# Selective scan of the last unit: its decays in PSUM in runs of 512, the initial state added to the first drive, and more of its elementwise products on GpSimd

### Which function is being tuned?

```python
x = x + 0.5 * ffn(_layernorm(x), Wg, bg, W1, b1, W2, b2, gamma, beta)
x = x + mamba(_layernorm(x), in_proj_w, conv_w, conv_b, x_proj_w, dt_proj_w, dt_bias, A_log, D_param, out_proj_w)
x = x + 0.5 * ffn(_layernorm(x), Wg, bg, W1, b1, W2, b2, gamma, beta)

def ffn(x, ...):                       # 8 experts, D = 128, DFF = 512
    cw = top2_of_softmax(x @ Wg + bg)  # (tokens, 8), two of them not zero
    out = sum(cw[:, e:e+1] * (gelu(x @ W1[e] + b1[e]) @ W2[e] + b2[e]) for e in range(8))
    return layernorm(out) * gamma + beta

def mamba(h, ...):                     # D_INNER = 256, D_STATE = 16, float32
    x, z = split(h @ in_proj_w)
    x = silu(causal_conv4(x) + conv_b)
    dt_low, B, C = split(x @ x_proj_w)
    dt = softplus(dt_low @ dt_proj_w + dt_bias)
    # for each token t: state (256, 16)
    #   state = exp(dt_t * A) * state + dt_t * B_t * x_t
    #   y_t   = sum over the 16 states of state * C_t
    y = y + D_param * x
    return (y * silu(z)) @ out_proj_w
```

### What does the change do?

The own unit's decays no longer lie in three SBUF buffers of 1032 elements. They are written as runs of 512 elements into the four PSUM banks that the FFN uses (`work`), the last four of the sixteen into SBUF tiles of the softplus. The lanes lose their extra element: element 0 of each lane's decay is zeroed once (`zero`), and the state that enters, times the decay of the first token (`opening`, `open`), is added to element 0 of the drive ahead of each quarter's scan. Each scan becomes two instructions of 512. Both halves' sums over states share one PSUM bank, and the second FFN cycles over five banks, the four `work` banks and the freed one. VectorE's own drives read dt * x from a PSUM copy that ScalarE makes (`keep_dtu`). GpSimd makes four of the eight own drives instead of one, and six of the eight products with C, which VectorE made before. The buffers of loaded B and C rows go from five to eight. The orders of all engines are changed in many places.

```diff
-BC = 5
-DECAYS = 3
+BC = 8
+LATE = 4
...
-in_x 3, heat 5, x_proj 3, dt_proj 3, heat 6, in_z, heat 7, heat 8, heat 9, heat 10, ysum 0 0, ysum 0 1, ysum 0 2,
-ysum 0 3, out_proj 0, ysum 1 0, turn_x 4, w1 4 0 0, w1 4 0 1, w1 4 0 2, w1 4 0 3, w1 4 1 0, w1 4 1 1, w1 4 1 2, w1 4
-1 3, w1 4 2 0, logits 2, w1 4 2 1, w1 4 2 2, w1 4 2 3, w1 4 3 0, w1 4 3 1, w1 4 3 2, w1 4 3 3, w1 4 4 0, w1 4 4 1,
-w1 4 4 2, w2 4 0, ysum 1 1, ysum 1 2, w1 4 4 3, ysum 1 3, w2 4 1, turn_cw 4, out_proj 1, base 4, w2 4 2, w2 4 3, w2
...
+in_x 3, heat 5, heat 7, heat 6, x_proj 3, dt_proj 3, in_z, heat 8, ysum 0 0, ysum 0 1, ysum 0 2, ysum 0 3, heat 9,
+out_proj 0, turn_x 4, w1 4 0 0, w1 4 0 1, w1 4 0 2, w1 4 1 0, w1 4 0 3, w1 4 1 1, logits 2, w1 4 1 2, w1 4 2 0, w1 4
+2 1, ysum 1 0, w1 4 1 3, w1 4 3 0, w1 4 2 2, w1 4 2 3, ysum 1 1, w1 4 3 1, w1 4 3 2, w1 4 4 0, w1 4 3 3, turn_cw 4,
+w2 4 0, base 4, w1 4 4 1, w1 4 4 2, w2 4 1, w1 4 5 0, ysum 1 2, w1 4 5 1, w1 4 4 3, w2 4 3, w1 4 6 0, w2 4 2, ysum 1
+3, w1 4 5 2, w1 4 5 3, w1 4 6 1, w1 4 7 0, out_proj 1, w1 4 6 2, w1 4 6 3, w1 4 7 1, w2 4 4, w1 4 7 2, w1 4 7 3,
...
-fold 2 11, squares 3, fold 2 12, z_silu, fold 2 13, fold 2 14, fold 2 15, decay 0 2, decay 0 1, decay 0 0, decay 0
-3, decay 1 0, scale_u, decay 1 3, decay 1 1, decay 1 2, turn_x 4, w1 4 0 0, w1 4 0 1, w1 4 0 2, w1 4 0 3, w1 4 1 0,
...
+11, squares 3, fold 2 12, z_silu, fold 2 13, fold 2 14, fold 2 15, keep_dtu, open, decay 0 0, decay 0 1, scale_u,
+decay 0 3, decay 0 2, decay 1 0, decay 1 1, decay 1 3, decay 1 2, turn_x 4, w1 4 0 0, w1 4 0 1, w1 4 0 2, w1 4 1 0,
...
-2, fold 2 9, drive 2 5, join 1, fold 2 10, ratio 3, dt_read 3, fold 2 11, softplus 3, fold 2 12, z_silu, fold 2 13,
-fold 2 14, drive 3 1, fold 2 15, drive 3 0, drive 4 1, join 2, drive 4 2, scan 0 2, scan 0 1, carry 2, scan 0 0,
-carry 1, carry 0, drive 4 0, seen 0 0, drive 3 3, seen 0 1, seen 0 2, scan 0 3, carry 3, seen 0 3, scan 1 0, y_gate
-0, seen 1 0, m_add 0, pre_norm 2, pre_apply 2, scan 1 1, scan 1 2, drive 4 3, seen 1 2, seen 1 1, scan 1 3,
-route_top 2, seen 1 3, route_rest 2, y_gate 1, m_add 1, gate 4 0, pre_norm 3, gate 4 1, gate 4 2, pre_apply 3, gate
...
+2, fold 2 9, drive 2 5, fold 2 10, dt_read 3, ratio 3, join 1, fold 2 11, softplus 3, opening, fold 2 12, fold 2 13,
+z_silu, fold 2 14, zero, fold 2 15, drive 3 1, drive 3 0, join 2, scan 0 0, carry 0, scan 0 1, carry 1, scan 0 2,
+carry 2, scan 0 3, carry 3, seen 0 3, drive 4 2, drive 4 3, y_gate 0, m_add 0, pre_norm 2, scan 1 0, pre_apply 2,
+scan 1 1, route_top 2, route_rest 2, scan 1 2, gate 4 0, scan 1 3, gate 4 1, seen 1 3, gate 4 2, gate 4 3, y_gate 1,
+m_add 1, pre_norm 3, gate 4 4, pre_apply 3, gate 4 5, route_top 3, gate 4 6, route_rest 3, gate 4 7, out_norm 4,
...
-pre_norm 0, pre_norm 1, beta 0, beta 1, out_norm 0, m_norm 0, drive 0 1, out_norm 1, m_norm 1, drive 1 2, drive 1 7,
-out_norm 2, m_norm 2, drive 2 6, drive 2 7, out_norm 3, m_norm 3, drive 3 2, pre_norm 2, pre_norm 3, beta 2, beta 3,
-out_norm 4, out_norm 5""",
+pre_norm 0, pre_norm 1, beta 0, out_norm 0, m_norm 0, drive 0 1, beta 1, out_norm 1, m_norm 1, drive 1 2, drive 1 7,
+out_norm 2, m_norm 2, drive 2 6, drive 2 7, out_norm 3, m_norm 3, drive 3 2, drive 4 0, drive 3 3, seen 0 0, seen 0
+1, seen 0 2, drive 4 1, pre_norm 2, seen 1 0, seen 1 1, beta 2, seen 1 2, pre_norm 3, out_norm 4, beta 3, out_norm 5""",
...
-    RUN = 4 * W + 8
+    RUN = 4 * W
...
+    BANK, BEFORE = {}, {}
+    for step in USES:
+        f, used = step[1], sum((a[1] >= FFN1) == (step[1] >= FFN1) for a in BANK)
+        choice = range(WB) if f < FFN1 else (WB, 0, 1, 2, 3)
+        BANK[step] = choice[used % len(choice)]
+        earlier = [a for a in BANK if BANK[a] == BANK[step] and a != step]
+        BEFORE[step] = earlier[-1] if earlier else None
+
+    RUN_BANK, RUN_BEFORE = {}, {}
+    for run_ in RUNS:
+        at = len(RUN_BANK)
+        RUN_BANK[run_] = at % WB if at < len(RUNS) - LATE else at + LATE
+        earlier = [a for a in RUN_BANK if RUN_BANK[a] == RUN_BANK[run_] and a != run_]
+        RUN_BEFORE[run_] = earlier[-1] if earlier else None
...
+        sp_all = sb("sp_all", [P, LATE, H, W])
+        tanh_x, sp_r, sp_b, sp_c = (sp_all[:, i] for i in range(LATE))
...
-            return run_.rearrange("p (n h t) -> p n h t", h=H, t=P + 1)
+            return run_.rearrange("p (n h t) -> p n h t", h=H, t=P)
 
         def drive_run(k, q):
             return drive[:, QUARTERS * k + q, :]
 
-        def decay_run(k, q):
-            return decay[:, DECAY.index(("decay", k, q)) % DECAYS, :]
+        def decay_bank(k, q, part_):
+            if RUN_BANK[k, q, part_] < WB:
+                return work[RUN_BANK[k, q, part_]]
+            return flat(sp_all[:, RUN_BANK[k, q, part_] - len(RUNS)])
...
+        work_all = ctx.enter_context(nc.psum_tensor("work", [P, WB, 4 * P], F32))
...
+        work = [work_all[:, i, :] for i in range(WB)] + [p_y[1][:, :]]
+        dtu_bank = p_pre[:, 0:H * W].rearrange("p (h t) -> p h t", h=H)
+        carry_col = part[:, 0]
+
+        def y_half(k):
+            return p_y[0][:, H * P * k:H * P * k + H * P]
...
-                dst = lanes(drive_run(k, i))[:, :, :, 1:P + 1]
+                dst = lanes(drive_run(k, i))
                 x = dtu_own[:, :, P * k:P * k + P]
+                if ops is nc.vector:
+                    eng.wait_ge(dtu_copied, 1)
+                    x = dtu_bank[:, :, P * k:P * k + P]
                 b = loaded_part("load_b", OWN, i)[:, :, P * k:P * k + P]
...
-                    v.tensor_tensor(columns_at(0, 0), flat(faded[:, r]), flat(part[:, r]), ALU.add).then_inc(joined, 1)
+                    v.tensor_tensor(faded[:, r], faded[:, r], part[:, r], ALU.add).then_inc(joined, 1)
+                    dve.wait_ge(joined, 2 * r)
+                    dve.wait_ge(opened, 1)
+                    v.tensor_tensor(faded[:, r], faded[:, r], first[:, 0], ALU.mult).then_inc(joined, 1)
+
+            def zero():
+
+                dve.wait_ge(gate_done, gates_done(FFN1 - 1, E - 1))
+                lanes_ = work_all[:, :, :].rearrange("p b (l t) -> p (b l) t", t=P)
+                v.memset(lanes_[:, :, 0:1], 0.0).then_inc(zeroed, 1)
+                dve.wait_ge(sp, softplus_done(OWN))
+                lanes_ = sp_all[:, :, :, :].rearrange("p b h (l t) -> p (b h l) t", t=P)
+                v.memset(lanes_[:, :, 0:1], 0.0).then_inc(zeroed, 1)
+
+            def opening_():
+
+                dve.wait_ge(sp, softplus_done(OWN))
+                dve.wait_ge(a_made, 2)
+                for k in range(2):
+                    t = dt_own[:, :, P * k:P * k + 1].rearrange("p (a h) t -> p a (h t)", a=1).to_broadcast([P, NS, H])
+                    last = v.tensor_tensor(first[:, k], a_neg[:, :, :].rearrange("p h n -> p n h"), t, ALU.mult)
+                last.then_inc(opening, 1)
 
             def scan(k, q):
-                dve.wait_ge(decay_made, nth("act", "decay", k, q))
+                states = slice(4 * q, 4 * q + 4)
                 dve.wait_ge(*driven(OWN + k, q))
                 if k == 0:
-                    dve.wait_ge(joined, 2 * (OWN - 1))
+                    dve.wait_ge(joined, 2 * (OWN - 1) + 1)
+                    given = faded[:, OWN - 1, states]
                 else:
                     dve.wait_ge(carried, nth("dve", "carry", q))
-                x = drive_run(k, q)
-                v.tensor_tensor_scan(x, decay_run(k, q), x, 0.0, ALU.mult, ALU.add).then_inc(scanned, 1)
+                    given = carry_col[:, states]
+                starts = columns_at(k, 0, q, 1)
+                v.tensor_tensor(starts, starts, flat(given), ALU.add).then_inc(entered, 1)
+                dve.wait_ge(entered, nth("dve", "scan", k, q))
+                for part_ in range(2):
+                    dve.wait_ge(decay_made, decays_done(k, q, part_))
+                    x = drive_run(k, q)[:, 4 * P * part_:4 * P * part_ + 4 * P]
+                    v.tensor_tensor_scan(x, decay_bank(k, q, part_), x, 0.0, ALU.mult, ALU.add).then_inc(scanned, 1)
 
             def carry(q):
-                dve.wait_ge(scanned, nth("dve", "scan", 0, q))
-                dve.wait_ge(folded, folds_of(OWN - 1, 2 * (QUARTERS + q) + 1))
-                v.tensor_copy(columns_at(1, 0, q, 1), columns_at(0, P, q, 1)).then_inc(carried, 1)
+                dve.wait_ge(scanned, scans_done(0, q, 1))
+                dve.wait_ge(opened, 1)
+                dve.wait_ge(joined, 2 * (OWN - 1))
+                states = slice(4 * q, 4 * q + 4)
+                v.tensor_tensor(flat(carry_col[:, states]), columns_at(0, P - 1, q, 1), flat(first[:, 1, states]),
+                                ALU.mult).then_inc(carried, 1)
...
             def decay_(k, q):
-                at = DECAY.index(("decay", k, q))
                 act.wait_ge(sp, softplus_done(OWN))
-                if at >= DECAYS:
-                    act.wait_ge(scanned, nth("dve", "scan", *DECAY[at - DECAYS][1:]))
-                for n in range(4):
```

(90 more changed lines are left out.)

119 lines of the change are left out of this document (53 added, 66 removed).

### What did one profiled run look like?

The page is one execution under the profiler, slowest core; times in us unless marked ns, Lnnn a source line. Parts: engine busy times, 40 slices in busy tenths (PEclk is TensorE's granted clock), DMA queues, the critical chain, the costliest instruction groups (busy, mean ns, idle before and its releaser), DMA issues. The chain is left out here.

```text
span 260.9 us, 4679 instructions; the slowest of 8 cores (257.5 to 260.9 us)
## 1 busy us (share of the span) xinstructions
PE 218.0 (84%) x1497; PEld 191.9 (74%) x1497; DVE 197.3 (76%) x578; ACT 191.5 (73%) x454; POOL 39.2 (15%) x59
## 2 busy tenths in 40 slices
PE   7699999999979998698698977767209978999992
PEld 7699999989869896597598876343002858899992
DVE  1768855425998878699959999898999989965412
ACT  2695695559898898995898997469799269619660
POOL 2002031100400110065400028200300010020101
PEclk9999999999997999999689999995555899999998
DMA  5998300004400000640000550005722200000000
GB/s 137 243 257 217 69 1 0 3 5 154 170 1 3 1 3 5 166 160 0 0 1 3 168 160 3 0 1 87 323 63 102 76 0 3 1 0 4 10 3 10
DMA packets 11796, 17.03 MB, mean 65 GB/s; under 512 B 1806, under 2 KB 7932, under 8 KB 11772
## 3 DMA queue, kind: packets, MB, share of 16 engines
q1 hardware_dynamic: 11580, 16.45, 21.5%
q10 hardware_dynamic: 192, 0.28, 0.3%
HBM read 16.47 MB, written 0.26 MB: 64 GB/s over the span
## 5 line engine op out<-in xcount | busy, mean ns | idle before, releaser
L966 ACT ACTIVATE hid<-work,cols 128x256 f32<-128x256 f32 (+1 forms) x192 | 69.7, 447 | 18.9 <-PE work L1079 12.6
L1160 PE MATMUL work<-w,hid 128*128 128x128 f32 x640 | 78.1, 277 | 0.7 <-DVE acc L724 0.6
L1160 PEld LDWEIGHTS work<-w,hid 128*128 128x128 f32 x640 | 74.3, 192 | 2.9 <-DVE acc L724 1.2
L1077 PE MATMUL work<-x_hi,w_hi 128*128 128x256 f32 x128 | 42.6, 333 | 11.0 <-ACT hid L966 7.6
L1033 ACT ACTIVATE p_y<-after,a_neg 128x256 f32<-128x256 f32 x96 | 40.7, 465 | 13.3 <-DVE drive L854 12.9
L724 DVE SCALAR_TENSOR_TENSOR acc<-work,cw,acc 128x128 f32<-128x128 f32 x80 | 24.7, 344 | 17.9 <-PE work L1160 16.3
L1078 PE MATMUL work<-x_lo,w_hi 128*128 128x256 f32 x128 | 37.8, 295 | 0.0
L1079 PE MATMUL work<-x_hi,w_lo 128*128 128x256 f32 x128 | 37.7, 295 | 0.0
L854 DVE SCALAR_TENSOR_TENSOR drive<-p_y,drive 128x256 f32<-128x256 f32 x96 | 35.7, 416 | 2.1 <-ACT p_y L1033 2.0
L1077 PEld LDWEIGHTS work<-x_hi,w_hi 128*128 128x128 f32 x128 | 26.1, 204 | 14.7 <-ACT hid L966 8.1
L443 POOL TENSOR_TENSOR drive<-dtu,bc 128x512 f32<-128x512 f32 x10 | 17.7, 1798 | 65.9 <-DVE dtu L833 40.8
(11 more groups left out here) (156 smaller groups left out, 305.9 us busy)
## 6 DMA issues: line engine op xcount, KB each, us to landing
bc<-bc_scratch SPq DMA_DIRECT2D x20, 512.0 KB, 7.2
w<-in_L_ffn_W SPq DMA_DIRECT2D x8, 256.0 KB, 7.6
w1f<-in_L_ffn_W SPq DMA_DIRECT2D x7, 256.0 KB, 5.7
drive<-in_L_attn_conv_w SPq DMA_DIRECT2D x1, 512.0 KB, 8.4
xs<-in_tokens SPq DMA_DIRECT2D x1, 384.0 KB, 7.1
w1f<-in_L_ffn_W ACTq DMA_DIRECT2D x1, 256.0 KB, 3.7
drive<-in_L_attn_in_proj_w SPq DMA_DIRECT2D x1, 256.0 KB, 6.0
xs<-in_tokens SPq DMA_DIRECT2D x1, 128.0 KB, 3.9
```

The costliest lines, as they stand in the source:

```text
L966: s.activation(hid_part(f, e, m), bank(("w1", f, e, m))[:, 0:P * PASSES[f][1]], ACT.Gelu, bias=b1_col[:, e * M + m:e * M + m + 1]).then_in ...
L1077: t_.matmul(dst, hi_w, hi_x, start=first, stop=False)
L1160: last = t_.matmul(bank(step)[:, j * D:j * D + D], hid_part(f, e, m)[:, j * P:j * P + P], w2[:, e, m, :], start=m == 0, stop=m == M - 1)
```

### What were the times without the change?

| | |
|---|---|
| time, median of 3 runs | 261.08 us (260.2 to 262.02) |
| the profiled execution, slowest core's span | 260.9 us |
| spans of the 8 cores in it | 257.5 to 260.9 us |
| busy share: PE, DVE, ACT, POOL | 84%, 76%, 73%, 15% |
| DVE busy in 190 to 200, 200 to 210, 210 to 220, 220 to 230 us | 9.97, 9.88, 8.93, 9.28 us |
| PE busy in 190 to 200, 230 to 240, 240 to 250 us | 4.22, 10.00, 9.88 us |
| POOL busy in 190 to 210 us | 0.00 us |
| ACT decays of the own unit, 64 of 128 elements | 19.2 us, 6.5 us idle ahead of them on a scan |
| GpSimd half drives (128x512), all 10 of them | mean 1798 ns |
| granted PE clock 180 to 200, 200 to 210, 210 to 250 us | 0.50, 0.79, 1.00 |

### What did the forecast say?

VectorE, over nine tenths busy, was taken to bound the kernel until the second half's gate, TensorE after it. 261.1 - 2.5 (gate earlier) - 2.5 (less behind it) = 256 us, 251.5 to 260.5 in eight cases of ten.

### What happened to the run time?

Change in run time: +2.9%.

The kernel after takes 269.24 us (268.88 to 270.06, 4 runs) beside 261.55 us for the kernel before: ratio 1.0287, 95% interval 1.024 to 1.0335. It is slower by 7.7 us; 256 us was forecast. In some executions of any of these kernels the cores of one die show a lower granted clock and the time is some per cent longer; times and ratios compared here are of the executions without that.

A forecast was written before the change was run, and what follows sets the result against it.

The forecast's parts named there:

- the sum: Whole kernel: 261.1 us, less 2.5 for the earlier second gate, less 2.5 for work behind it, gives 256 us.
- New waits: Ahead of the second gate: about 2.5 of VectorE's 5 us lost on GpSimd's products, decays waiting for a bank's scan, and routing.
- VectorE loses 10.2 us of drives and products and gains about 5: Own unit: three drives and six products leave VectorE, 10.2 us; additions, extra scan instructions, zeroing and waits leave some 5.
- GpSimd takes 2.5 us a piece and is in time for the first gate: Own unit: nine GpSimd pieces of about 2.5 us; its first-half chain ends near 206 us, in time.
- the second gate moves from 229.4 to 227 us: Second half's output gate: comes at about 227 instead of 229.4 us, after about 2.5 us lost in waits.
- Behind the gate 3.6 us of TensorE's work is gone, 1.1 us comes back: After the second gate: seven first-layer and two second-layer blocks moved ahead, 3.6 us; 1.1 returns waiting for norm and transpose.
- The way to be slower: GpSimd and VectorE slow each other: Own unit: GpSimd pieces 3.6 us, VectorE stretched, second gate at 234 us, kernel 264 us; slower had chance 0.07.
- the additions among them at 0.35 us each: VectorE at the lanes' start: eight additions with their wait, 0.35 us each, 2.8 us in all.

### Why was the prediction wrong?

The kernel was forecast at 256 us and took 269.24 us, 7.7 us more than before instead of 5 us less. Two steps of the sum failed. New waits were put at 2.5 us: between the two output gates alone VectorE stood idle for 8.2 us, against 1.0 us before. And the sum had no term for VectorE's instructions being held by GpSimd, which took 7.1 us on the slowest core.

**The main cause of the slowdown: VectorE stood still while GpSimd worked.** VectorE's instructions with two SBUF operands that met a GpSimd instruction could not finish before that one ended: an addition of 8 elements took 2.33 us beside a GpSimd product of 2.37 us, and 0.16 us elsewhere. With only operands of these small operations moved to PSUM, and the same work on GpSimd, the ratio to the kernel before fell from 1.0287 (1.024 to 1.0335) to 1.0151 (1.0057 to 1.0244), about half of the slowdown. The span of the median core fell from 266.0 to 259.0 and 259.8 us in two runs, beside 255.8 to 259.1 us for the kernel before on the same chip. The one of these operations whose two inputs stayed in SBUF, a product of 32 elements, was still held in that run where it met a whole half drive of GpSimd: 1.28 and 1.32 us on two cores, 0.19 to 0.23 us on the others. The Trainium skill, "SBUF — State Buffer", section "Who interferes with whom", states this: a VectorE instruction with two SBUF inputs contends with a GpSimd instruction that reads SBUF, one with at most one SBUF input (outside the two-port modes) does not, and the shared ports are an exclusive lock. The trace agrees: 0.20 us with a PSUM operand, 1.18 us without for the same 32 elements.

**A second cause, smaller: late rows of B.** The change issues a load of C's rows second of eight, among B's, and lets all eight be in flight. GpSimd's first own drive began 4.2 us behind the start of dt * x (median core) instead of 0.8 us, and VectorE waited 2.4 us on the slowest core, 0 to 2.0 us on the others. With B's rows loaded first the first scan began 2.8 us earlier; the ratio was 1.0225 (1.0136 to 1.0313), not clear of the 1.0287. The two gains overlap: the first scan began 2.7 us earlier with the small operands in PSUM, and 4.6 us earlier with both and further edits.

**Why the forecast gain did not come either: open in part.** With both causes mended, three idle products for the clock, and normalisation and logits moved ahead, the ratio was still 1.0096 (1.0053 to 1.0138). From the first scan to the end the median core took 68.9 us against 68.0 us before, though VectorE's work had shrunk. TensorE's busy time behind the first gate had not: it was 42.7 us before, and at a lower clock 44.5 us after the change and 43.5 us with the small operands in PSUM. From the end of the second quarter's scan in the second half, at 212.4 us on one core, it had no gap until the second output projection at 231.0 us. This points to TensorE's backlog as the bound, but no run shows it. Giving TensorE that half's first sums ahead of this scan, at the price of 1.2 us more for VectorE, shortened the stretch from first scan to end by 0.9 us; but its clock between the gates was then 1.00 on seven cores instead of 0.93, and the one core that still had 0.93 took 69.1 us, no less than the 68.5 to 68.9 us of the cores with 0.93 without that step.

A part of the loss between the gates is the clock's. In this stretch it was 1.00 before the change and 0.82 or 0.88 after it (0.61 and 0.64 from 217 to 226 us on the slowest core). Cores of one execution differ in it: after the change the three with 0.88 took 27.4 to 27.6 us from gate to gate, the five with 0.82 took 27.8 to 28.9 us; with both causes mended a core with 0.88 took 27.4 us and those with 0.93 about 26.1 us; with TensorE's first sums moved forward as well, 23.9 us at 0.93 and 22.8 us at 1.00. From these differences I estimate that the clock accounts for 3 to 4.5 us of the 10 us by which this stretch grew; no run changed it alone. Waits for PSUM banks that still held decays are a further part; sparing TensorE these waits by other banks, which brought waits of their own, saved 0.9 us.

Point by point:

- *VectorE loses 10.2 us of drives and products and gains about 5.* Right as a count of work. Wrong as a time: in the slowest core 7.1 us of VectorE's busy time was being held, and the sum had nothing for it.
- *GpSimd takes 2.5 us a piece and is in time for the first gate.* Right: products took 2.35 us, drives 2.46 us, and the last product of the first half ended at 206.4 us, as forecast. GpSimd's speed was not the trouble.
- *About 2.5 us of the gain is lost in new waits; the second gate moves from 229.4 to 227 us.* This step failed: the gate came at 239.5 us. Between the gates VectorE stood idle for 8.2 us (median), against 1.0 us before; on the slowest core 3.2 us were for the first accumulator, 1.5 us for the logits, the rest mostly short waits on TensorE.
- *Behind the gate 3.6 us of TensorE's work is gone, 1.1 us comes back.* The stretch did shrink, by 3.7 us, to 27.8 us. The error was to count it as gain: the blocks moved ahead of the second output projection stand on the way to the gate, and by the chain of waits TensorE had no gap there for 18 us. That is read from the trace; no run took these blocks back without other changes that cost time. From the first gate to the end the time grew from 49.4 to 55.7 us.
- *The way to be slower: GpSimd and VectorE slow each other.* Named, with 264 us and a small chance. It priced a slower GpSimd, from its mean of 1798 ns, and only mentioned that VectorE's instructions would be stretched too. GpSimd kept its pace in the own unit; VectorE's shortest instructions paid. The change had given VectorE's drives and most of its scans a PSUM operand and left the small operations, on the path ahead of every scan, with two in SBUF. The diff shows this, and the forecast had counted the additions among them at 0.35 us each.

### What carries over to other kernels?

Before work goes to GpSimd, list VectorE's instructions with two SBUF operands that will run beside it: each can cost as long as the GpSimd instruction that it meets, 1.2 or 2.35 us here, however small it is. Moving one operand to PSUM took that away at no cost here. Work moved from behind a gate to ahead of it can be a gain only where its engine has idle time ahead of the gate, so look for that engine's gaps there first. And before a gain of 1 us is put down to an edit, compare cores with the same granted clock: here 0.9 us went away in that comparison.

### What did the runs show of the hardware that was not expected?

- The hold has no proportion to the held instruction: 8 elements took 1.09, 1.24 and 2.33 us, according to how much of GpSimd's instruction was left.
- The same goes for scans. A pair of scans of 512 elements took 2.34 us with its decays in PSUM, or in SBUF with GpSimd at rest, and 4.74 us with its decays in SBUF beside a GpSimd product of 2.35 us.
- GpSimd can be held too. With the small operands in PSUM, VectorE's product with C (two SBUF operands) and two half drives on GpSimd met at 205.3 us: the product took 2.06 us instead of 1.22, the two half drives 3.50 us instead of 2.49.
- The cores of one execution differ in the granted clock of the same stretch, and in its length with it: 1.00 and 22.8 us on seven cores, 0.93 and 23.9 us on the eighth.
- With three idle products in a gap of 3.7 us TensorE's granted clock was 1.00 and 0.88 until 221.5 us (1.00 and 0.61 without them), and 0.50 from there to 226 us, when the work came, behind a stretch of 4.5 us with 2.03 us busy. The fall moved and was not prevented.
